# Cross attention scores of two pairs of heads issued together

**Profiler page.** One profiled execution on the slowest core, in us unless ns is written; L12 is line 12 of the kernel. 1 busy time (PEld: TensorE's weight loads), 2 busy tenths in 40 slices (PEclk: granted clock), 3 DMA queues, 4 the chain that ended last, 5 costly groups with the idle time before them and its releaser, 6 DMA issues. The chain is left out here.

```text
span 3245.9 us, 61051 instructions
## 1 busy us (share of the span) xinstructions
PE 3006.8 (93%) x22689; PEld 2419.1 (75%) x22689; DVE 2338.5 (72%) x4405; ACT 1595.8 (49%) x3656; POOL 808.9 (25%) x968
## 2 busy tenths in 40 slices
PE   7999999997899799999999949999999979999999
PEld 5666666664899688888888836666666668888888
DVE  5665666665776688888888757878786777777776
ACT  3333333432321455555555427666575755555555
POOL 1220221221565111111111043241423012222222
PEclk9999999999899899999999969999999989999999
DMA  6324332320221677777777631212120042222222
GB/s 266 111 85 164 131 124 98 130 82 23 67 60 34 211 251 240 238 253 242 238 247 247 236 103 62 80 44 82 43 68 12 8 140 85 75 76 75 75 75 69
DMA packets 144825, 401.85 MB, mean 124 GB/s; under 512 B 39056, under 2 KB 47760, under 8 KB 131680
## 3 DMA queue, kind: packets, MB, share of 16 engines
q1 hardware_dynamic: 106176, 323.30, 29.2%
q0 software_dynamic: 18976, 50.45, 5.3%
q10 hardware_dynamic: 19456, 25.18, 2.2%
HBM read 344.09 MB, written 54.76 MB: 123 GB/s over the span
## 5 line engine op out<-in xcount | busy, mean ns | idle before, releaser
L1465 POOL DMA_INDIRECT xg<-normed_rows,idx x128 | 125.7, 982 | 660.6 <-PE psum L1547 590.9
L2661 POOL TENSOR_TENSOR mixf<-act 128x256 f32<-128x256 f32 x128 | 143.6, 1122 | 470.7 <-DVE act L2942 470.7
L174 POOL TENSOR_SCALAR ve<-mv 128x1 f32<-128x1 f32 x112 | 36.8, 329 | 832.8 <-DVE mv L774 592.0
L1562 PE MATMUL psum<-xT_hi,wgu_hi 128*128 128x192 f32 (+1 forms) x1536 | 228.9, 271 | 4.2 <-ACT aT_lo L1529 4.2
L1562 PE MATMUL psum<-xT_lo,wgu_hi 128*128 128x192 f32 (+1 forms) x1536 | 223.5, 268 | 0.0
L1562 PE MATMUL psum<-xT_hi,wgu_lo 128*128 128x192 f32 (+1 forms) x1536 | 223.1, 267 | 0.0
L1601 DVE TENSOR_TENSOR wgu_lo<-wgu,wgu_hi 128x1408 fp32r<-128x1408 f32 x128 | 202.6, 1624 | 22.9 <-ACT wgu_hi L1489 22.8
L1562 PEld LDWEIGHTS psum<-xT_hi,wgu_hi 128*128 128x128 f32 (+1 forms) x1536 | 191.2, 183 | 28.8 <-ACT wgu_hi L1489 21.5
L1502 ACT ACTIVATE eth<-psum 128x192 f32<-128x192 f32 (+1 forms) x192 | 63.2, 329 | 299.2 <-PE psum L1562 296.1
L2019 ACT ACTIVATE scratch<-psum,smin 128x512 f32<-128x512 f32 x256 | 173.6, 685 | 65.7 <-DVE smin L2411 62.7
L1562 PEld LDWEIGHTS psum<-xT_lo,wgu_hi 128*128 128x128 f32 (+1 forms) x1536 | 191.2, 183 | 0.0
(11 more groups left out here) (436 smaller groups left out, 8555.0 us busy)
## 6 DMA issues: line engine op xcount, KB each, us to landing
wgu<-in_w_gu_dram SPq DMA_DIRECT2D x64, 1408.0 KB, 6.1
w_slot<-w_split SPq DMA_DIRECT2D x21, 2048.0 KB, 9.5
wd<-in_w_d_dram SPq DMA_DIRECT2D x64, 512.0 KB, 8.6
w_raw<-in_w_dram SPq DMA_DIRECT2D x128, 256.0 KB, 2.6
expert_out<-yo ACTq DMA_DIRECT2D x64, 256.0 KB, 5.2
w_slot<-w_split SPq DMA_DIRECT2D x28, 512.0 KB, 4.9
wd<-in_w_d_dram SPq DMA_DIRECT2D x64, 192.0 KB, 9.1
w_split<-w_slot SPq DMA_DIRECT2D x4, 2048.0 KB, 9.9
```

The source lines that it names most:

```text
L1465: pool.indirect_dma_start(out=xg[b][0:w, t, :], out_offset=None, in_=rows, in_offset=bass.IndirectOffsetOnAxis(ap=idx[b][0:w, t:t + 1], ax ...
L1562: ins = pe.matmul(bank(2 + m)[0:w, gu * CAP:(gu + 1) * CAP], wgu2[b][wp][:, gu, kc, m0:m0 + w], xT2[b][xp][:, kc, :], start=(i == 0 and kc ...
L2661: pool.tensor_tensor(mixf[:, g % LAG, :], act2[:, g % LAG, 0, :], act2[:, g % LAG, 1, :], ALU.add).then_inc(sy["f_mix"], 1)
```

**Timings so far.**

| what | value |
|---|---|
| time, median of 3 runs | 3244.31 us (3241.39 to 3251.09) |
| the profiled execution's own time | 3247.66 us |
| its span | 3245.9 us |
| PE (matmul) busy | 3006.8 us, 93% |
| PEld (weight load) busy | 2419.1 us, 75% |
| DVE busy | 2338.5 us, 72% |
| ACT busy | 1595.8 us, 49% |
| row minima, L2411 | x128, 155.4 us, mean 1217 ns |
| exponentials, L2019 | x256, 173.6 us, mean 685 ns |
| stretch 2345 to 2400 us: PE, DVE, ACT busy | 52.53, 50.20, 42.35 of 55 us |
| granted TensorE clock in that stretch | 1.00 |

**Computes.**

```python
def _L1_xattn_ref(q, k, v, gamma):        # 8 heads; 32 rows per head
    qk = jnp.einsum('bhdq,bhdl->bhql', qh, kh) * scale     # contraction over 32
    sm = jax.nn.softmax(qk, axis=-1)                       # over 512 keys
    ret = jnp.einsum('bhql,bhdl->bhdq', sm, vh)
    return gamma * ret.reshape(B, Dv, Lq)
```

**Modification.** On even steps TensorE now issues the scores of two pairs (four heads) together: for each of the three products, four matmuls on the four row groups into banks 0 to 3. It signals once when the second head is done and once when the fourth is. It waits until all exponentials of earlier pairs are done (`2 * q` in place of `2 * (q - 1)`), on every issue but the first of a stretch. VectorE takes the minima of both pairs one after the other on even steps. ScalarE's order is unchanged.

```diff
             def scores(q):
                 b, n = (q // PAIRS) % 2, q % PAIRS
-                g, lc, r = pair_at(n)
+                g, lc, _ = pair_at(n)
...
-                if q % HP >= 2:
-                    pe.wait_ge(sy["sexp_ready"], 2 * (q - 1))
+                if q % HP:
+                    pe.wait_ge(sy["sexp_ready"], 2 * q)
                 for m, (hp, cp) in enumerate(PRODUCTS):
-                    for k in range(2):
-                        rows = slice((r + k) * LD, (r + k + 1) * LD)
-                        ins = pe.matmul(bank_pair(2 * (q % 2))[:, k, :], h2[b][hp][rows, g, lc * P:(lc + 1) * P],
+                    for r in range(HPT):
+                        rows = slice(r * LD, (r + 1) * LD)
+                        ins = pe.matmul(bank(r), h2[b][hp][rows, g, lc * P:(lc + 1) * P],
                                         cx2[b][cp][rows, g, :], start=(m == 0), stop=(m == 2))
-                ins.then_inc(sy["s_psum"], 1)
+                        if m == 2 and r % 2:
+                            ins.then_inc(sy["s_psum"], 1)
...
                 for i in range(HP + 3):
-                    if i < HP:
+                    if i < HP and i % 2 == 0:
                         scores(q0 + i)
...
                 for i in range(HP + 4):
-                    if i < HP:
+                    if i < HP and i % 2 == 0:
                         minima(q0 + i)
+                        minima(q0 + i + 1)
                     if 2 <= i < HP + 2:
                         turned_copy(q0 + i - 2)
```

**Estimate beforehand.** Attention, close to three limits with TensorE nearly full, becomes bound by a closed loop: 5.8 us summed, 6.0 on average against 5.30, so 0.7 us on 62 intervals, about 44 us. Predicted 3290 us, range 3262 to 3330.

**After the run.** Run time went up by 1.6%.

| kernel | median us | runs | ratio to before, 95% interval |
|---|---|---|---|
| before | 3243.09 | 3241.39 to 3251.09 | 1 |
| changed | 3297.86 | 3284.12 to 3301.48 | 1.0159 (1.0143 to 1.0176) |

The change costs 52 to 55 us: the ratio gives 52 (0.0159 of 3243), and the two medians lie 54.8 apart. The forecast was 3290 with 3262 to 3330.

The account below looks back on a forecast made before the run.

Parts of the forecast that it names:

- The loop, term by term: In attention, the closed loop from scores through minimum, exponentials and copy back to TensorE was summed to 5.8 us.
- Four row groups side by side: On TensorE, four heads' scores run side by side as two do now; if not, scores take 0.9 us more, about 3340.
- The saved TensorE time turns into waiting: In attention, TensorE saves some 58 us over 64 issues, and this turns into waiting.
- the rival in which the saving counts: VectorE and ScalarE fill the loop's gaps, period falls near 5.0 us, kernel about 3225 us; chance of faster 0.06.
- The mean loop of 6.0 us: In attention, VectorE's own work of 5.3 to 6 us makes some loops longer, so 6.0 us on average.
- The 44 us for the loop: In attention, the loop against 5.30 us costs 0.7 us on 62 intervals, about 44 us.

**Why the prediction was right in direction and near in size.**

**The main cause.** The cross attention runs in four stretches of 32 pairs of heads. One issue of scores now fills all four score banks, so scores and exponentials take turns. In a clean loop the turn takes 5.71 us for two pairs of heads, where the kernel before took 5.30 on average. With exponentials that read a constant tile and no longer hold the banks, the changed kernel takes 3247.3 us in place of 3297.9; the same edit leaves the kernel before at 3244.5, where it was 3244.1. The bank wait is therefore shown to be the cost, and not the joint issue or the two minima in a row. With only the wait put into the kernel before it took 3457.6 us, so the joint issue gives back most of what the wait costs.

**The loop, term by term: right.** Forecast were 1.0 us from scores to minimum, 1.26 to the exponentials, 1.34 for two of them, 0.65 for the copy between the pairs, 1.45 for the other two and 0.1 back. Measured were 1.00, 1.26, 1.37, 0.49, 1.44 and 0.15. The sum was put at 5.8 and is 5.71. Moving that copy behind all four exponentials gave clean loops of 5.19 us and a kernel of 3280.2.

**Four row groups side by side: right.** The forecast took it that four heads' scores run side by side as two heads' had. They hold TensorE 0.90 us, as two heads' did. The Trainium skill, "TensorEngine Tiling (Array Packing)", section "Theoretical Speedup", puts a contraction of 32 at up to four times; the trace agrees in kind, with twice the heads in the same 0.90 us. The same page of the Trainium skill, section "PSUM Bottleneck", warns that tiling speeds TensorE but not the emptying of PSUM. That is this case: the four exponentials and the copy hold ScalarE for 3.3 us of the 5.71 and the banks cannot be refilled meanwhile.

**The saved TensorE time turns into waiting: right.** The forecast had TensorE save some 58 us of work and wait instead. TensorE is busy 28 us less in the profile, where part of its work runs at the lower clock and so is busy longer. With unused matmuls in its gaps and the clock of the stretches at 1.00 it is busy 3005.4 us, of which the 180 unused ones are an estimated 58 (0.96 us for three): some 59 less than the 3006.8 of before. In a clean loop of the changed kernel it waits 1.04 us for exponentials. Even with the banks freed the joint issue brought nothing over the pairwise one (3247.3 against 3244.5), so the rival in which the saving counts, 3225 us, did not come about. TensorE's longest waits are then for VectorE's copies (10.3 of 60 us); the granted clock was 0.94 in the same 60 us, and its share was not separated.

**The mean loop of 6.0 us: right number, part of the reason wrong.** The 15 loops of the second stretch take 89.24 us (first to last issue, 2190.63 to 2279.87), 5.95 each. The step said that VectorE's other work lengthens some. It was often ScalarE's other work inside the circle: with an input conversion of 0.62 us (line 2005) between the copy and the next exponentials the loop went from 5.71 to 6.22.

**The 44 us for the loop: near; the clock was left out.** The sum took 0.7 us over 62 intervals. There are 15 loops in a stretch, 60 in all. With the clock held at full by unused matmuls in TensorE's gap the kernel took 3286.4 us, 42 over the 3244.1 of before, so the loop's term was about right, if a little large. Left out was TensorE's clock, which the sum put at nothing: the granted clock was 0.87 and 0.91 over 80 us of the first and the last stretch, where before it was 1.00 in parts of all four. The unused matmuls put it back to 1.00 in all four and took 11.5 us off the kernel (3286.4 from 3297.9). So of the 54 us between these medians about 42 are the loop with what surrounds it and about 12 the clock, taking the unused matmuls themselves as free. That the time came out 8 us above the forecast is this missing term, less the little by which the loop's was too large. The Trainium skill, "TensorE: Matmul & The Clock Gate", section "What's actually happening", says the default state is throttled and activity releases the throttle; the trace agrees, with the filled gap at 1.00 and the empty one at 0.87. By that rule, idle time in TensorE is a reason to expect a cost of the clock; the prediction named the idle time and priced only the loop. The size of this cost could not have been read from the loop alone: the second stretch ran the same loops at 1.00, and single runs of the changed kernel took from 3284 us, at a clock of 0.974 over the whole run, to 3306, at 0.967.

A small part stays open: the profiled execution of the changed kernel is 8.6 us longer outside the minima of the four stretches. About 2.9 of it lies ahead of the first minimum, in work that the change does not touch; the cause of the rest is not known.

**What to carry to other kernels.**

Count buffers before counting saved engine time: an issue that fills every bank at once turned a pipeline into a circle here, and the period of a clean circle, 5.8 us summed from single durations and gaps of the old trace, came within 0.1 us of the measured 5.71. Compare that period with what two old steps took. Then, if the engine that gave up work will idle in each turn, add a term for its clock, and ask whether its own work lies inside the circle; if it does, a lower clock lengthens the turn, as it did from 6.80 to 10.15 us where only the wait was put into the kernel before.

**What the runs showed of the hardware.**

The size of the clock's effect when TensorE is inside the loop was not expected. With the wait alone put into the kernel before, clean loops took 6.8 us, yet the granted clock over 100 us of a stretch was 0.66 and many loops took about 10 us (10.15 in one with the clean loop's work at the lower clock), for a total of 3457.6 us in place of the 3320 to 3355 forecast. In the changed kernel TensorE had about 1 us of slack per loop, and a loop at the low clock cost mostly about 1.5 us more.

Unused matmuls paid for themselves: 180 of them, about 0.96 us busy for each three, made the kernel 11.5 us faster. They ran in the gap of 1.04 us that TensorE had spent waiting in each loop, and the granted clock of the stretches rose from 0.87 to 1.00 in the first and from 0.91 to 1.00 in the last.
